# First attention of a decoder layer: wide score products from spread keys, the causal mask added by TensorE

### What is the reference?

```python
def reference(x, ctx, pos, mask, attn_W, xattn_W, ffn_W):   # 16 sequences x 64 tokens, width 512
    # first attention: 32 heads of 16, 8 key/value heads, each shared by 4 query heads
    xq = rope((x @ Wq).reshape(b, s, 32, 16))
    xk = rope((x @ Wk).reshape(b, s, 8, 16))
    xv = (x @ Wv).reshape(b, s, 8, 16)
    xk, xv = jnp.repeat(xk, 4, axis=2), jnp.repeat(xv, 4, axis=2)
    scores = jnp.einsum('bqhd,bkhd->bhqk', xq, xk) / math.sqrt(16)
    scores = jnp.where(causal, scores, -jnp.inf)
    out = jnp.einsum('bhqk,bkhd->bqhd', jax.nn.softmax(scores, axis=-1), xv)
    x = layernorm(x + out.reshape(b, s, 512) @ Wo)
    # second attention: 32 heads of 128, keys and values from ctx; then the clustered linear layer
    x = layernorm(x + xattn(x, ctx, pos, mask))
    x = layernorm(x + ffn(x))
    return x
```

### What was edited?

Query weights are laid out so that the head of a group comes first (`by_turn`), and a tile's rotated queries are turned as they are, by 4 transposes. Keys are written by GpSimd into a zeroed tile (`spread`) of 4 blocks of 128 columns; a block holds two key heads, each in the 16 columns that its query heads have, and zeros elsewhere. 4 transposes turn them. High and low parts are split after the transposes, out of PSUM, by ScalarE and VectorE. A unit's scores are 2 x 3 products of 64 rows and 256 columns in place of 8 of 64 columns; ahead of them one product of 64 rows and 512 columns puts -2^120 at each masked place (`rows_q`, `bars`). ScalarE copies the scores to SBUF; the masked selection on VectorE is gone. The lists of all engines are reordered: in the first tile keys are turned into a bank of their own, all four units' scores stand ahead of the next projection, and the casts of the output weights come behind the first scores. One gather of the rotary table moves from before the first tile's sums to behind them.

```diff
-NEG1 = -1e38
+BAR = -2.0 ** 120
-        stack_q = cut(r1.take(H1 * 64), h=H1, r=64)
-        stack_k = cut(r1.take(G1 * 128), g=G1, r=128)
-        qT1 = cut(r1.take(16 * P), b=2, j=16, q=S)
-        kT1 = cut(r1.take(G1 * P), g=G1, n=P)
+        rows_q = cut(r1.take(P), j=2, q=S)
+        bars = cut(r1.take(512), x=8, k=S)
+        r1.take(4 * 608)
+        qT1 = [cut(v, b=2, e=HG, q=S) for v in parts(r1, HG * P)]
+        kT1 = [cut(v, b=2, i=4, k=S) for v in parts(r1, 4 * P)]
+        r1.take(1024)
+        spread = f1.take(4 * 144)
+        spread_k = cut(spread, i=4, x=144)[:, :, 0:P].rearrange("p i (g r) -> p i g r", g=2)[:, :, :, 0:D1]
...
+        def by_group(w, c):
+            return w[:, c, 0:E].rearrange("p (g e d) -> p g e d", g=G1, e=HG)
+        def by_turn(w, c):
+            return w[:, c, 0:E].rearrange("p (e g d) -> p g e d", e=HG, g=G1)
...
+        def key_bank(t):
+            return banks[3 if is_first(t) else 0]
...
             def pt_stage(v, u):
-                if u < 2:
-                    pe.wait_ge(s_qke, 6 * v + 5 + u)
-                else:
+                if u >= 2 or not is_first(v):
                     pe.wait_ge(s_pl, 4 * v + u - 1)
...
-                pe.wait_ge(s_pl, 4 * v + 2 * half_ + 2)
+                pe.wait_ge(s_pl, 4 * v + 3 + half_)
...
-            QK = (TX, TR[0], TR[1])
-            def qk_stage(t, first):
-                pe.wait_ge(s_ql, t + 1)
+            def q_turns(t):
+                pe.wait_ge(s_qs, t + 1)
+                if not is_first(t):
+                    pe.wait_ge(s_kl, t)
                 if isinstance(t, int) and t == 1:
                     pe.wait_ge(r_table, 1)
-                for j, (kind, n) in enumerate((("q", 0), ("q", 1), ("k", 0), ("q", 2), ("q", 3), ("k", 1))):
-                    if j == 2:
-                        pe.wait_ge(s_kl, t + 1)
-                    if j >= 3:
-                        pe.wait_ge(s_qke, 6 * t + j - 2)
-                    elif j > 0 and not first:
-                        pe.wait_ge(s_pl, 4 * t - 2 + j)
-                    for i in range(4):
-                        m = 4 * n + i
-                        src = f32(stack_q[:, 2 * m:2 * m + 2, :].rearrange("p h r -> p (h r)")) \
-                            if kind == "q" else f32(stack_k[:, m, :])
-                        mm = pe.transpose(QK[j % 3][:, i * P:(i + 1) * P], src, ident[:])
-                    mm.then_inc(s_qk, 1)
+                for e in range(HG):
+                    mm = pe.transpose(TX[:, e * P:(e + 1) * P], t1q[:, e * P:(e + 1) * P], ident[:])
+                mm.then_inc(s_qt, 1)
+            def k_turns(t):
+                pe.wait_ge(s_ks, t + 1)
+                if not is_first(t):
+                    pe.wait_ge(s_ql, t + 1)
+                for i in range(4):
+                    mm = pe.transpose(key_bank(t)[:, i * P:(i + 1) * P], spread[:, i * P:(i + 1) * P], ident[:])
+                mm.then_inc(s_kt, 1)
             def wo_stage(v, t, first):
                 pe.wait_ge(s_al, v + 1)
                 if first:
                     pe.wait_ge(s_w1ol, HG)
                 product(out_bank(v)[:], lambda a, c: at1[a][:, c, :, :].rearrange("p b q -> p (b q)"),
-                        lambda b, c: w1out[b][:, 2 * (c % 2) + c // 2, :], 4).then_inc(s_wo, 1)
+                        lambda b, c: w1out[b][:, c, :], 4).then_inc(s_wo, 1)
             def s_stage(t, units, first):
                 even, odd = units
-                pe.wait_ge(s_qke, 6 * t + 3 + 3 * (even // 2))
+                heads = slice(even, even + 2)
                 if even >= 2 or not first:
                     pe.wait_ge(s_cp, 4 * t + odd - 1)
-                for i in range(4):
-                    g = 4 * (even // 2) + i
-                    for b in range(2):
+                else:
+                    pe.wait_ge(s_bar, 2)
+                for u in units:
+                    rows = slice(S * (u % 2), S * (u % 2) + S)
+                    pe.matmul(SB[u % 2], rows_q[rows].rearrange("p j q -> p (j q)"),
+                              bars[rows].rearrange("p x k -> p (x k)"), start=True, stop=False,
+                              skip_group_check=True)
+                if even == 0:
+                    pe.wait_ge(s_ql, t + 1)
+                    pe.wait_ge(s_kl, t + 1)
+                for b in range(2):
+                    for n, (a, c) in enumerate(PASSES):
                         for u in units:
                             rows = slice(S * (u % 2), S * (u % 2) + S)
-                            mm = pe.matmul(SB[u % 2][:, (4 * b + i) * S:(4 * b + i + 1) * S],
-                                           qT1[rows, b, 2 * g:2 * g + 2, :].rearrange("p j q -> p (j q)"),
-                                           kT1[rows, g, b * S:(b + 1) * S], start=True, stop=True)
-                            if i == 3 and b == 1:
+                            mm = pe.matmul(SB[u % 2][:, 4 * S * b:4 * S * b + 4 * S],
+                                           qT1[a][rows, b, heads, :].rearrange("p e q -> p (e q)"),
+                                           kT1[c][rows, b, :, :].rearrange("p i k -> p (i k)"),
+                                           start=False, stop=(n == 2), skip_group_check=True)
+                            if b == 1 and n == 2:
                                 mm.then_inc(s_s, 1)
...
+                if not old:
+                    s_stage(i, (2, 3), True)
+                    b_stage(i + 1, False)
+                    pe.wait_ge(s_rk, i + 1)
+                    pe.wait_ge(s_vr, i + 1)
+                    kv_stage(i + 1, False)
+                    table_turn()
+                    q_turns(i + 1)
+                    pt_stage(i, 0)
+                    pe.wait_ge(s_rq, i + 2)
+                    a_stage(i + 2)
+                    pt_stage(i, 1)
+                    k_turns(i + 1)
+                    pt_stage(i, 2)
+                    pt_stage(i, 3)
+                    return
                 b_stage(i + 1, False)
-                s_stage(i, (2, 3), not old)
                 if oldest:
                     x1_stage(w, i)
-                if old:
-                    pv_stage(v, 0, not oldest)
-                    pv_stage(v, 1, not oldest)
-                else:
-                    table_turn()
-                pt_stage(i, 0)
+                s_stage(i, (2, 3), False)
+                pv_stage(v, 0, not oldest)
+                pv_stage(v, 1, not oldest)
+                q_turns(i + 1)
                 if oldest:
                     pe.wait_ge(s_x1l, i - 1)
                 else:
                     pe.wait_ge(s_rk, i + 1)
                     pe.wait_ge(s_vr, i + 1)
                 kv_stage(i + 1, False)
-                pt_stage(i, 1)
+                pt_stage(i, 0)
                 if ahead:
                     pe.wait_ge(s_rq, i + 2)
                     a_stage(i + 2)
-                if old:
-                    wo_stage(v, i, not oldest)
+                pt_stage(i, 1)
+                k_turns(i + 1)
+                wo_stage(v, i, not oldest)
                 pt_stage(i, 2)
                 pt_stage(i, 3)
-                qk_stage(i + 1, False)
...
-            def first_high(t):
-                act.wait_ge(s_qs, t + 1)
+            def q_high(t):
+                act.wait_ge(s_qt, t + 1)
                 if not is_first(t):
-                    act.wait_ge(s_qk, 6 * t)
-                copy(stack_q.rearrange("p h (a b d) -> p h a b d", a=2, b=2)[:, :, 0],
-                     bcast(t1q.rearrange("p (h d) -> p h d", h=H1), 2, 2), s_qh)
+                    act.wait_ge(s_s, 4 * t)
+                copy(qT1[0].rearrange("p b e q -> p e b q"),
+                     banks[0][:].rearrange("p (e b q) -> p e b q", e=HG, b=2), s_qh)
             def key_high(t):
-                act.wait_ge(s_ks, t + 1)
-                copy(stack_k.rearrange("p g (a b d) -> p g a b d", a=4, b=2)[:, :, :, 0],
-                     bcast(t1k.rearrange("p (g d) -> p g d", g=G1), 2, 4), s_kh)
+                act.wait_ge(s_kt, t + 1)
+                copy(kT1[0].rearrange("p b i k -> p i b k"),
+                     key_bank(t).rearrange("p (i b k) -> p i b k", i=4, b=2), s_kh)
+            def scores_copy1(v, u, first):
+                act.wait_ge(s_s, 4 * v + u + 1)
+                if u >= 2 or not first:
+                    act.wait_ge(s_sub, 4 * v + u - 1)
+                copy(sc1[u % 2], banks[5 + u % 2][:], s_cp)
...
-            def turned_copies(t):
...
-                first_high(0)
+                x_high(1)
+                q_high(0)
                 key_high(0)
                 value_raw(0)
-                for h in range(HG):
-                    w1out_high(h)
-                turned_copies(0)
             def tile_steps(i):
                 following, ahead, old, oldest = tile_stages(i)
                 v, w = i - 1, i - 2
+                scores_copy1(i, 0, not old)
+                scores_copy1(i, 1, not old)
...
```

(212 more changed lines are left out.)

3 lines of the change are left out of this document (2 added, 1 removed).

### What did one profiled run look like?

One profiled execution on the slowest core, in us unless ns is written; L12 is line 12 of the kernel. 1 busy time (PEld: TensorE's weight loads), 2 busy tenths in 40 slices (PEclk: granted clock), 3 DMA queues, 4 the chain that ended last, 5 costly groups with the idle time before them and its releaser, 6 DMA issues.

```text
span 782.3 us, 13562 instructions
## 1 busy us (share of the span) xinstructions
PE 756.1 (97%) x4809; PEld 646.6 (83%) x4809; DVE 535.1 (68%) x1019; ACT 289.5 (37%) x620; POOL 388.4 (50%) x377
## 2 busy tenths in 40 slices
PE   6799999999999999999999999999999999999996
PEld 4588888898888888888888888888888888888874
DVE  4889999986666665665656557556655655577777
ACT  4666666643232323322232233222322323233435
POOL 7766766783644534463444445354444624443203
PEclk9999999999999999999999999999999999999999
DMA  7800004022353222222332322233232222141002
GB/s 185 214 18 18 17 17 125 5 70 72 84 144 93 55 54 82 55 54 63 92 86 54 80 54 54 54 80 78 61 103 54 54 54 81 28 113 22 3 0 108
DMA packets 107875, 53.55 MB, mean 68 GB/s; under 512 B 80448, under 2 KB 96960, under 8 KB 107840
## 3 DMA queue, kind: packets, MB, share of 16 engines
q1 hardware_dynamic: 107008, 51.51, 25.6%
q10 hardware_dynamic: 576, 1.05, 0.4%
q0 software_dynamic: 256, 0.52, 0.3%
HBM read 32.62 MB, written 2.10 MB: 44 GB/s over the span
## 4 chain that ended last, share of the span: by engine, by line
PE 81%; DVE 9%; POOL 4%; issue 3%; DMA 1%; ACT 1%; SPq 0%; DVEq 0%; POOLq 0%
PE bank L761 23%; PE bank L697 22%; PE bank L507 13%; PE s_bank L773 7%; DVE arena_r L1660 3%; PE bank L531 2%; PE bank L745 2%; DVE small L1756 2%; PE bank L919 2%; PE bank L586 2%; POOL arena_f L1429 1%; PE s_bank L745 1%; POOL arena_f L1424 1%; DVE arena_f L1744 1%; DMA arena_f<-in_L_attn_Wo 1%
## 5 line engine op out<-in xcount | busy, mean ns | idle before, releaser
L761 PE MATMUL bank<-arena_r 128*128 128x512 f32 x768 | 192.0, 399 | 0.0
L697 PE MATMUL bank<-arena_r 128*128 128x512 f32 x720 | 185.3, 400 | 0.5 <-DVE arena_r L1660 0.5
L1028 ACT ACTIVATE arena_r<-bank 128x256 fp32r<-128x256 f32 (+2 forms) x217 | 96.1, 471 | 191.6 <-PE bank L728 105.7
L761 PEld LDWEIGHTS bank<-arena_r 128*128 128x128 f32 x768 | 139.7, 188 | 27.4
L697 PEld LDWEIGHTS bank<-arena_r 128*128 128x128 f32 x720 | 130.8, 188 | 29.6 <-DVE arena_r L1660 0.8
L507 PE MATMUL bank<-arena_r 128*128 128x256 f32 (+1 forms) x1056 | 147.4, 295 | 1.3 <-DVE arena_r L1660 0.6
L507 PEld LDWEIGHTS bank<-arena_r 128*128 128x128 f32 x1056 | 137.5, 191 | 9.2 <-DVE arena_r L1660 2.4
L1660 DVE TENSOR_TENSOR arena_r<-bank,arena_r 128x256 fp32r<-128x256 f32 (+2 forms) x185 | 88.8, 497 | 46.5 <-ACT arena_r L1028 45.4
L1501 POOL TENSOR_TENSOR arena_f<-arena_f 128x512 f32<-128x512 f32 x30 | 39.2, 1305 | 110.2 <-DVE arena_f L1849 110.2
L1898 DVE COPY_PREDICATED arena_f<-mask_i,small 128x512 f32<-128x512 int32 x32 | 41.6, 1301 | 52.2 <-ACT arena_f L1028 52.2
L1866 DVE TENSOR_TENSOR arena_f<-bank,arena_f 128x512 f32<-128x512 f32 x64 | 43.8, 685 | 42.6 <-PE bank L761 42.5
(11 more groups left out here) (160 smaller groups left out, 1112.0 us busy)
## 6 DMA issues: line engine op xcount, KB each, us to landing
arena_f<-arena_f SPq DMA_DIRECT2D x120, 128.0 KB, 2.5
arena_f<-in_L_xattn_Wo SPq DMA_DIRECT2D x8, 1024.0 KB, 5.6
arena_f<-in_L_xattn_Wq SPq DMA_DIRECT2D x14, 512.0 KB, 4.0
arena_f<-in_x SPq DMA_DIRECT2D x8, 256.0 KB, 3.0
arena_f<-in_x SPq DMA_DIRECT2D x1, 2048.0 KB, 10.4
arena_f<-in_L_xattn_Wk SPq DMA_DIRECT2D x8, 256.0 KB, 3.0
arena_f<-in_L_xattn_Wv SPq DMA_DIRECT2D x8, 256.0 KB, 3.3
arena_f<-in_ctx SPq DMA_DIRECT2D x8, 256.0 KB, 3.1
```

The source lines that it names most:

```text
L697: mm = pe.matmul(BQ2[f][:], w2q_s[a][:, e, j, f, :], xT[b][:, e, tok], start=(e == 0 and n == 0), stop=(e == EC - 1 and n == 2))
L761: mm = pe.matmul(BO2[i][:], at2[a][:, h, i * P:(i + 1) * P], w2o_s[b][:, h, :], start=(h == 0 and n == 0), stop=(h == HG - 1 and n == 2))
L1028: act.activation(dst, src, ACT.Copy).then_inc(done, 1)
```

### What were the times without the change?

| | before |
|---|---|
| time, median of three | 788.21 us |
| profiled execution: its own time | 784.15 us |
| its span | 782.3 us |
| TensorE busy | 756.1 us (97%) |
| VectorE busy | 535.1 us (68%) |
| GpSimd busy | 388.4 us (50%) |
| ScalarE busy | 289.5 us (37%) |
| first attention, about 0 to 180 us: 8 tiles, time from one tile's first scores to the next one's in tiles 2 to 4 | 18.95 us |
| VectorE, masked selection from PSUM (L1744), 32 in all | 23.8 us, 740 and 749 ns each |
| VectorE, low part of the query stack (L1660, 128x1024), 9 in the first 190 us with one of the weights | 11.3 us, 1253 ns each |
| GpSimd, low part of the key stack (L1447) in tile 3 | 2.26 us |

### What was expected?

The prediction took TensorE, almost gapless, and VectorE, nearly full, to bound the first attention's 18.95 us tile. Six tiles' 14 us plus the first tile's 7 made about 21 us saved: 766 us, range 758 to 776.

### What happened to the run time?

Faster: a run takes 2.5% less time than it did.

The kernel with the change took 768.81 us (median of four runs, 764.86 to 769.90) against 788.27 us before; the ratio is 0.975, interval 0.971 to 0.978. The profiled execution was the fastest of the four, 764.86 us with a span of 763.0, against 784.15 and 782.3.

The account below looks back on a forecast made before the run.

Parts of the forecast that it names:

- TensorE's part: 16 transposes fewer, 2.1 us, and the 0.5 us wait ahead of the turns: First attention's tile, TensorE: 24 transposes (3.20 us) become 8 (about 1.05), 2.1 us less, 2.6 with the wait ahead of them.
- Wide products cost nothing more: First attention's score stage on TensorE: 12 wide and two mask products should take about the 1 us of now.
- VectorE to 15.2 us, GpSimd 2.26 us less: First attention's tile: VectorE drops selections and half the query split, gains a key split, net 2.6 us less; GpSimd loses its key split.
- Tile 16.3 to 17, say 16.6, 14 us in six tiles: First attention's tile falls from 18.95 us to about 16.6, 2.3 us less in each of six tiles.
- First tile: scores 5 us earlier, 7 us net with a shorter tile: First attention's first tile: scores start near 17 rather than 22 us; weight casts give part back, shorter tile included, net about 7.
- The second attention follows earlier at its own pace: Behind the first attention: the second starts earlier and keeps its own pace, with no gain or loss of its own.
- The way to the other side: Rival, first attention: keys' path makes a loop of waits, 1.5 us more in each of six tiles, 790 us; slower 0.04.

### Why was the prediction right in sum, and where a step missed?

The forecast was 766 us, 758 to 776; measured were 768.81, against 788.27 before (ratio 0.975, 0.971 to 0.978).

*What the time came from.* The main cause is the tile of the first attention: it fell from 18.95 to 16.30 us in the third to seventh tile because TensorE's list and VectorE's both became shorter, by 2.2 and 2.7 us. With the mask taken off VectorE in the old kernel and TensorE's list left as it was, the tile stayed at 18.95 us (785.24 us against 787.34). With the spread keys and wide products but the mask back on VectorE, it was 18.36 us (779.34 us in all). With both, and 16 transposes given back to TensorE, it was 18.02 us (778.39 us), 1.72 more for 1.74 us of transposes. After the change the tile is as long as TensorE's list, with 16.27 of 16.30 us busy. Before it, and with the mask back on VectorE, it was 0.45 and 0.82 us longer than the longest list, as the engines also waited for each other. The new order of the lists was not run by itself; it stands in the last two of these runs and not in the first. So one list shorter alone brought 0.00 to 0.93 us of the 2.65.

*TensorE's part: 16 transposes fewer, 2.1 us, and the 0.5 us wait ahead of the turns.* The sum of 2.6 us was right, in part by luck. By starts the turns went from 3.20 to 0.74 us, 2.46 and not 2.1: the forecast priced the eight that stay at 0.13 us each, and they take 0.09. The score stages, put at nothing, took 0.26 us more. The two misses nearly cancel. TensorE's busy time in a tile fell by 2.23 us and its idle time from 0.45 to 0.03. The forecast read the wait off without its cause. It wasn't VectorE's load: in the old kernel with the mask taken off VectorE it was still 0.42 us, with 2.5 us less on that engine. It came from the query stack's low part, which stood behind the last unit's sum and so at the end of the softmax's chain, 14.4 us behind the scores with either load. In the new lists the queries are turned ahead of the last units' sums, and the wait is gone.

*Wide products cost nothing more.* Nearly: 0.13 us more a stage, two stages a tile, mask included. Two products of 64 rows in the two halves of the array start together (99.91 us both) and the next pair follows 0.12 us later. That agrees with the Trainium skill, TensorEngine Tiling (Array Packing), section Theoretical Speedup, which gives a factor of up to two where the contracted dimension is at most 64.

*VectorE to 15.2 us, GpSimd 2.26 us less.* Right: 17.76 to 15.02 us, and 13.40 to 11.15.

*Tile 16.3 to 17, say 16.6, 14 us in six tiles.* The mechanism was right and the term too small: six tiles gave 15.9 us. The forecast had left 0.4 us for TensorE to wait now and then; it doesn't wait at all.

*First tile: scores 5 us earlier, 7 us net with a shorter tile.* The start was right in the profiled pair, 5.67 us; with the output weights' casts put back ahead of the scores alone, scores started 5.05 us later and the kernel took 772.71 us, 3.9 more. How close the 5.67 is holds some luck: with the same lists up to the last tile, another execution started its scores 3.63 us later. The rest missed: the tile itself gained 0.18 us and not 2, so the net is 5.85. The casts moved into it take 3.82 us on VectorE in place of 2.5, the third unit's maximum waits for them and GpSimd stands 2.43 us. But they don't account for the miss: with the casts out of the tile it took 19.04 us, not less than its 18.33, and TensorE stood as long for the last two scalings. In that run VectorE waited 1.89 us for the query projection, whose rotation stands ahead of the fourth maximum. In both, part of that projection ran at the low clock (in the kernel after from about 16 to 23 us), and it took 4.10 and 3.82 us in place of 3.01; what the tile would take without that was not measured.

*The second attention follows earlier at its own pace.* This is the step that failed: between the seventh tile and it lies the last one, which the sum left out, and it gave back 2.52 us (37.05 to 39.57; 39.51 in the run with the casts put back, which has the same last tile). With no turns of queries and keys behind the last probabilities, VectorE takes their low parts only after the next scores have started; two low parts of weights stand ahead of the first maximum, as before, and now come behind them, so GpSimd's chain of subtractions starts 1.55 us later; and ScalarE copies the third and fourth unit's scores only behind the normed tile. With the weights' low parts put behind the first two maxima and the copies ahead of the normed tile, 1.22 us came back; of the other 1.30, 0.9 is two GpSimd instructions that got longer beside VectorE's moved ones. Behind the last tile both kernels take 591.3 us, as the step said.

In sum 21 us were forecast and 19.5 measured (19.3 between the profiled executions, to which the stretches belong): six tiles 1.9 us better, the start and first tile 1.2 and the last 2.5 us worse. That the misses have both signs brings the total closer than its parts.

*The way to the other side* was a loop of waits from the keys' longer path. It isn't there: TensorE turns the keys with a gap of 0.2 us behind the transposes ahead of them, and none of the first seven tiles was longer than before.

### What carries over to other kernels?

Where two engines are both more than nine tenths busy in a stage, taking work off one of them is worth little or nothing until the other one's list is shorter as well (0.00 and 0.59 us a tile here, and 2.65 for both); sum each engine's list for one round, and price a change by the longer list afterwards, not by what it takes away. Then follow the change to the rounds that aren't like the others: the first and the last have lists of their own, and here they missed the forecast by more than the six regular ones did. Work moved to a place where two engines read SBUF at once should be priced at its duration there.

### What did the runs show of the hardware?

- VectorE's subtraction of two tensors in SBUF, 128x512, took 0.68 us each (2.50 for four, which overlap) before the change, while GpSimd only issued transfers. After it the first two of four ran beside GpSimd's subtractions and took 1.16 and 1.53 us, and the two behind them 0.68 each again; GpSimd's second took 1.49 us in place of 1.05. The same pair met again in the reordered last tile: VectorE's two took 0.94 and 1.77 us, and GpSimd's 1.73 and 1.49 in place of 1.29 and 1.05. Subtractions out of PSUM beside GpSimd's kept their 0.68 us. The Trainium skill, GPSIMD Engine Reference, section 1. Specifications, says that GpSimd shares its SBUF interfaces with VectorE and contends with instructions that have two SBUF inputs; these traces agree, with 1.4 to 2.6 times the duration on VectorE and 1.3 to 1.4 on GpSimd.
- TensorE's clock fell to 1.2 GHz in the first 30 us of every profiled execution: before the change at about 17.7 us, right behind a stand of TensorE of 3.72 us that ended at 17.49, and after it at about 16 us, in a stand of 1.20 us that followed one of 0.69. In all five experiments it was low again for some us between 30 and 46 us. The longest and shortest times of one kernel go with it: 764.86 us at a mean granted clock of 0.994, 769.90 at 0.989; before the change 783.90 at 0.996 and 789.48 at 0.988. It isn't all of the spread: with the 16 transposes given back, 778.59 us had 0.991 and 779.03 had 0.994. In a tile the price can be read: the second tile of the same lists took 15.81 us at 2.4 GHz and 18.22 with the clock low for its first 5 to 6 us. Behind 48 us the granted clock is 1.00 in all seven traces.
- A product of 64 rows and 512 columns in either half of the array, with which the mask is added, takes 0.34 us for the pair, which serves two units; the masked selection of one unit on VectorE took 0.74 us, 0.63 by its starts.
- A pair of score products of 64 columns started each 0.11 us before the change, and a pair of 256 columns each 0.12 us after it. Four times the columns cost next to nothing at this size, which is why a block-diagonal layout with three quarters zeros in it, taken three times over, cost no more than the small products.
